# Segment sums in two tails: one of eight one-hots on ScalarE, GpSimd's additions in halves

## What was changed

In both tails, from the second set of the tail on, the second one-hot of every fourth step is made by ScalarE, as Relu(1 - Square(rel - node)), while VectorE makes the other seven of a set. TensorE waits for both ahead of such a step. GpSimd adds the first two and the last two of the four column groups of each step in instructions of their own; each waits for the same half of the step before. The first turn of the tail's loops is written out ahead of them.

```diff
@@ -233,6 +233,7 @@
 
         moved = {1: work[:, 0:8 * Q * R].rearrange("p (k q r) -> p k q r", q=Q, r=R),
                  3: work[:, 3072:3072 + 8 * Q * R].rearrange("p (k q r) -> p k q r", q=Q, r=R)}
+        square = {k: work[:, o + 8 * Q * R:o + 8 * Q * R + WIN // 2].bitcast(BF16) for k, o in ((1, 0), (3, 3072))}
 
 
         bank = [ctx.enter_context(nc.psum_tensor(f"bank{i}", [P, 512], F32)) for i in range(8)]
@@ -247,7 +248,7 @@
         x1_t x1_tc hsp hs_out hs_acc x1m p3_clear o_sc o_v o_neg o_t o_y o_z o_st o_mv o_ln o_inv o_cen o_out""".split()
         S = {n: sem("s_" + n) for n in names}
 
-        ph = [{n: sem(f"s_{n}_{p}") for n in "rows_ready hi mid_in mid parts_ready built mm moved added".split()} for p in (1, 3)]
+        ph = [{n: sem(f"s_{n}_{p}") for n in "rows_ready hi mid_in mid parts_ready built built_act squared mm moved added_low added".split()} for p in (1, 3)]
         for p, k in zip(ph, (1, 3)):
             p["k"] = k
             p["stored"] = [sem(f"s_rows_stored{u}_{k}") for u in range(2)]
@@ -529,10 +530,26 @@
 
             def late_adds(p):
 
-                with pool.Fori(EARLY // 2, SETS // 2) as i:
+                cols = R if p is ph[0] else D
+
+                def two_sets(i):
                     for v in range(2):
                         for n in range(4):
-                            add(pool, nc.gpsimd, p, 8 * i + 4 * v + n, "moved", moved[p["k"]][:, 4 * v + n])
+                            k = 8 * i + 4 * v + n
+                            pool.wait_ge(p["moved"], k + 1 - 4 * EARLY)
+                            w = pool.value_load(at(wtab[0:1, :], k), min_val=0, max_val=NW - 1)
+                            a = acc[:, bass.ds(w, 1), :, 0:cols].rearrange("p w q r -> p (w q) r")
+                            sums = moved[p["k"]][:, 4 * v + n]
+                            if isinstance(k, int) and k == 4 * EARLY:
+                                pool.wait_ge(p["added"], k)
+                            else:
+                                pool.wait_ge(p["added_low"], k - 4 * EARLY)
+                            nc.gpsimd.tensor_tensor(a[:, 0:2], a[:, 0:2], sums[:, 0:2, 0:cols], ALU.add).then_inc(p["added_low"], 1)
+                            pool.wait_ge(p["added"], k)
+                            nc.gpsimd.tensor_tensor(a[:, 2:4], a[:, 2:4], sums[:, 2:4, 0:cols], ALU.add).then_inc(p["added"], 1)
+                two_sets(EARLY // 2)
+                with pool.Fori(EARLY // 2 + 1, SETS // 2) as i:
+                    two_sets(i)
             late_adds(ph[0])
 
 
@@ -698,10 +715,19 @@
                             k = 8 * i + 4 * v + n
                             act.wait_ge(p["mm"], k + 1)
                             act.wait_ge(p["added"], k - 7)
+                            if n == 0 and not (isinstance(i, int) and i == EARLY // 2 and v == 0):
+                                act.wait_ge(p["built_act"], 2 * i + v - EARLY)
                             nc.scalar.activation(moved[p["k"]][:, 4 * v + n, :, 0:cols], uslot(n, v, True)[:, :, 0:cols], ACT.Copy).then_inc(p["moved"], 1)
                             if n % 2 and not last:
                                 load_step(act, p, k + 8, n, v)
-                with act.Fori(EARLY // 2, FIX_TURN) as i:
+                        if not (last and v):
+                            k = 8 * i + 4 * v + 7
+                            nc.scalar.activation(square[p["k"]], node_of16[:, :], ACT.Square, scale=-1.0,
+                                                 bias=at(rel[:, 1, :], k)).then_inc(p["squared"], 1)
+                            act.wait_ge(p["squared"], 2 * i + v + 1 - EARLY)
+                            nc.scalar.activation(onehot[:, 3, 1, :], square[p["k"]], ACT.Relu, scale=-1.0, bias=1.0).then_inc(p["built_act"], 1)
+                two_sets(EARLY // 2, False)
+                with act.Fori(EARLY // 2 + 1, FIX_TURN) as i:
                     two_sets(i, False)
                 if p is ph[0]:
                     act.wait_ge(S["fix_q"], 1)
@@ -946,14 +972,21 @@
 
                 return [st for n in range(4) for st in ((lag + 1, add_step(p, n), 2, EARLY), (lag, build(p, n), 2, EARLY))]
 
+            def late_set(p, s):
+
+                for n in range(4):
+                    dve.wait_ge(p["mm"], 4 * s + n - 3)
+                    for t in range(1 if n == 3 and not (isinstance(s, int) and s == EARLY) else 2):
+                        last = V.tensor_scalar(onehot[:, n, t, :], node_of16[:, :], at(rel[:, t, :], 4 * s + n), None, ALU.is_equal)
+                    last.then_inc(p["built"], 1)
+
             def late_sets(p, first_set, last_set):
 
+                if first_set == EARLY:
+                    late_set(p, EARLY)
+                    first_set += 1
                 with dve.Fori(first_set, last_set) as s:
-                    for n in range(4):
-                        dve.wait_ge(p["mm"], 4 * s + n - 3)
-                        for t in range(2):
-                            last = V.tensor_scalar(onehot[:, n, t, :], node_of16[:, :], at(rel[:, t, :], 4 * s + n), None, ALU.is_equal)
-                        last.then_inc(p["built"], 1)
+                    late_set(p, s)
 
             def after_high(p, r, t):
 
@@ -1177,6 +1210,8 @@
                     k = 4 * s + n
                     pe.wait_ge(p["steprow"][4 * v + n], 16 * (i + 1))
                     pe.wait_ge(p["built"], k + 1)
+                    if alone and n == 3 and not (isinstance(s, int) and s == EARLY):
+                        pe.wait_ge(p["built_act"], s - EARLY)
                     if alone and not (isinstance(s, int) and s < EARLY + 2):
                         pe.wait_ge(p["moved"], k - 7 - 4 * EARLY)
                     elif alone and s == EARLY + 1:
```

## What the kernel has to compute

```python
# layer 0: softmax over the edges of one target, then the weighted sum
m = node_feats[src] + edge_feats
a = exp(m - seg_max[dst]) / segment_sum(ex, dst)[dst]
agg = segment_sum(m * a, dst, num_segments=N)
out = relu(agg @ W.T + b) + node_feats
# layer 1: normalised messages of edges and self loops
msg = h[src] * norm[:, None]
out = segment_sum(msg, dst, num_segments=N) + bias
```

## The kernel as it stood

| | before |
|---|---|
| median of 3 runs | 1678.97 us |
| profiled execution, its own time | 1684.56 us |
| its span in the profile | 1682.8 us |
| mean granted TensorE clock | 0.821 |
| busy: PE, weight loads, DVE | 1070.0, 867.2, 1268.8 us |
| busy: ACT, POOL | 898.5, 1198.5 us |
| one-hots of the tails, DVE (L955) | 416 instructions, 200.1 us |
| moves of the tails, ACT (L701) | 208 instructions, 77.8 us |
| additions of the tails, POOL (L312) | 208 instructions, 168.5 us |

### One profiled run, no edit

How to read it: one execution, slowest core, us unless ns; L and a number is a source line. 1 busy time by engine, 2 the same in 40 slices (tenths; PEclk the granted TensorE clock), 3 DMA queues, 4 the chain that set the end, 5 groups by cost and what they waited for, 6 DMA issues and landing times.

```text
span 1682.8 us, 57793 instructions
## 1 busy us (share of the span) xinstructions
PE 1070.0 (64%) x16277; PEld 867.2 (52%) x16277; DVE 1268.8 (75%) x3956; ACT 898.5 (53%) x2771; POOL 1198.5 (71%) x1249
## 2 busy tenths in 40 slices
PE   4658777777877788755521444554444568967775
PEld 2446666666666687654421444554444558842211
DVE  5468999999999999899962455555455559949998
ACT  1676766667666523388853233333333323348885
POOL 5766777777776057777777777777777746768886
PEclk9777987878888899999975666667666679979998
DMA  2244555555555343367743444444444434324453
GB/s 58 46 107 114 131 129 123 125 119 126 126 126 124 102 112 94 92 219 259 253 168 84 102 103 103 105 105 105 110 106 102 112 97 106 101 68 147 154 156 124
DMA packets 277278, 203.83 MB, mean 121 GB/s; under 512 B 93712, under 2 KB 245732, under 8 KB 277190
## 3 DMA queue, kind: packets, MB, share of 16 engines
q1 hardware_dynamic: 236398, 166.08, 34.4%
q0 software_dynamic: 25280, 25.74, 8.5%
q10 hardware_dynamic: 15512, 10.94, 2.4%
HBM read 124.53 MB, written 77.73 MB: 120 GB/s over the span
## 4 chain that ended last, share of the span: by engine, by line
DVE 27%; POOL 27%; issue 23%; PE 8%; ACT 5%; DVEq 4%; DMA 3%; POOLq 1%; ACTq 1%; SPq 1%
POOL work L575 22%; POOL acc L312 5%; DVE work L990 3%; DVE work L1112 3%; DVE work L1068 3%; PE bank L1195 3%; DVEq L307 2%; PE bank L1236 2%; DVE onehot L934 2%; DVE work L1001 2%; DVE work L1117 2%; DVE work L1073 2%; DVE work L1127 2%; DVE bank L991 2%; DVE work L982 2%
## 5 line engine op out<-in xcount | busy, mean ns | idle before, releaser
L1195 PE MATMUL bank<-steprow,onehot 128*128 128x65 bf16 (+1 forms) x14208 | 585.9, 207 | 317.3 <-DVE onehot L934 293.1
L1195 PEld LDWEIGHTS bank<-steprow,onehot 128*128 128x128 bf16 x14208 | 558.1, 107 | 344.7 <-DVE acc L312 187.5
L575 POOL DMA_INDIRECT work<-hs_dram,idx_now x392 | 380.1, 970 | 123.7 <-issue 119.2
L525 POOL DMA_INDIRECT work<-in_x,idx_now x360 | 354.6, 985 | 129.3 <-issue 111.4
L762 ACT ACTIVATE work<-work,ewe 128x64 f32<-128x64 f32 x392 | 98.9, 335 | 310.4 <-DMA work<-hs_dram,idx_now 310.4
L312 POOL TENSOR_TENSOR acc<-acc,work 128x260 f32 (+1 forms) x208 | 168.5, 810 | 133.1 <-issue 86.7
L934 DVE TENSOR_SCALAR onehot<-node_of,rel 128x512 bf16<-128x512 bf16 x768 | 251.0, 368 | 0.0
L962 DVE TENSOR_TENSOR work<-work 128x520 f32<-128x520 f32 x98 | 67.4, 688 | 223.0 <-ACT work L638 223.0
L312 DVE TENSOR_TENSOR acc<-acc,bank 128x260 f32 (+1 forms) x384 | 160.4, 418 | 57.8 <-issue 48.5
L955 DVE TENSOR_SCALAR onehot<-node_of,rel 128x512 bf16<-128x512 bf16 x416 | 200.1, 558 | 2.0 <-PE bank L1195 1.5
L701 ACT ACTIVATE work<-bank 128x260 f32<-128x260 f32 (+1 forms) x208 | 77.8, 385 | 158.5 <-PE bank L1195 109.8
(11 more groups left out here) (211 smaller groups left out, 1956.2 us busy)
## 6 DMA issues: line engine op xcount, KB each, us to landing
steprow<-rows_dram SPq DMA_DIRECT2D x488, 97.5 KB, 2.0
rows_dram<-work SPq DMA_DIRECT2D x98, 390.0 KB
x_dram<-work SPq DMA_DIRECT2D x49, 256.0 KB, 2.9
hs_dram<-work SPq DMA_DIRECT2D x49, 256.0 KB, 3.1
work<-x_dram SPq DMA_DIRECT2D x49, 256.0 KB, 2.9
work<-in_ef SPq DMA_DIRECT2D x97, 128.0 KB
work<-in_x SPq DMA_DIRECT2D x48, 256.0 KB, 2.9
out<-work SPq DMA_DIRECT2D x48, 256.0 KB, 3.0
```

What stands on the lines that cost most here:

```text
L525: nc.gpsimd.indirect_dma_start(g1[u][:, o:o + D], None, x[:, :], bass.IndirectOffsetOnAxis(ap=table[:, n0 + n:n0 + n + 1], axis=0)).then_i ...
L575: nc.gpsimd.indirect_dma_start(g3[u][:, n * D:(n + 1) * D], None, hs_d[:, :], bass.IndirectOffsetOnAxis(ap=idx_now[u][:, n:n + 1], axis=0) ...
L1195: last = T.matmul(u[:, q, 0:cols], onehot[:, n, t, q * P:(q + 1) * P], steprow[:, 4 * v + n, t, part, 0:cols], start=(t == 0 and part == 0 ...
```

## Measured

The edit cost 1.1% of the run time.

The changed kernel takes 1697.82 us (median of 4 runs, 1693.94 to 1699.91) against 1678.35 us: the ratio is 1.0112, with an interval of 1.0091 to 1.0133. It is slower by 19.5 us, a third of the 57 us forecast.

The account below looks back on a forecast made before the run. ScalarE was to become the tails' bound: 3.64 us a set plus 1.60 for Square, Relu and waits, 5.24 against 4.0 to 4.1. Over 50 sets, 50 x 1.15 = 57 us more: 1736 us, between 1708 and 1760 us.

Parts of the forecast that it names:

- The mechanism: In the tails, gaps around ScalarE's loads are its queue's work, so ScalarE becomes the bound by throughput: 5.24 us a set.
- The rival: ScalarE's 0.99 us gaps are mostly waiting, Square and Relu fit in, halves run at 0.92 us: 1662 us; faster 5%.
- ScalarE's need before the addition: In a tail, moves and load gaps hold ScalarE 1.82 us a pair of steps, 3.64 us a set of four.
- forecast excess of 1.15 us a set: ScalarE's 5.24 us a set against 4.0 to 4.1; over 50 sets in two tails, 57 us.
- two self waits: On ScalarE, Relu waits for Square and the next move for Relu, about 0.18 us each, 0.36 us a set.
- The pace before: Tail steps end every 1.00 us, 4.0 to 4.1 us a set, bound by GpSimd's additions and self waits.
- GpSimd's halves: Split additions in the tails: 0.46 to 0.57 us each, 0.92 to 1.15 us a step, no gain to speak of.
- VectorE's relief: VectorE loses one of eight one-hots a tail set, about 0.4 to 0.5 us; TensorE gains nothing from it.
- GpSimd's own chain: In the tails, 0.18 us self wait plus 0.82 us addition alone make the 1.00 us step; VectorE and TensorE close behind.
- the first theory behind it: Written for the early Square: ScalarE's throughput sets the time, so the order changes nothing, 1695 to 1701 us.

## Looking back

### Why the direction was right and the size wrong

**The main cause.** The changed kernel is 19.5 us slower (1678.35 to 1697.82 us) because ScalarE, which looks 60% idle in a tail, isn't: between its moves its queue issues loads, and Square and Relu bring what it has to get through from about 3.0 us a set of four steps to 4.44 us, above the 4.1 us at which GpSimd had set the pace. Three measurements carry this. Without Square and Relu, and all else as in the change, the kernel took 1676.56 us (ratio to the kernel before 0.9984). With ScalarE's one-hot but whole additions it took 1693.49 us (1.0090). And with Square and Relu kept but one of ScalarE's two loads a set left out, it took 1681.26 us (1.0022). One profiled execution of each says the same: the additions of the two tails take 213.5 us before, 229.6 with the change and 227.6 with ScalarE's one-hot and whole additions, but only 214.3 without Square and Relu and 215.8 without the one load.

**The mechanism, right.** The prediction said that the gaps around the loads are work of ScalarE's queue and that ScalarE would become the bound. The trace after shows moves, loads, Square and Relu end to end, with TensorE waiting 1.2 us a set for Relu. The rival, that the gaps are mostly waiting and the time falls to 1662 us, fails on the rows: from the issue of a load to the next move pass 0.54 us in the kernel before (1442.45 to 1442.99) and in the changed one (1448.98 to 1449.52), where ScalarE is the bound.

**The size, wrong: ScalarE's need before the addition.** Forecast were 1736 us, between 1708 and 1760 us. The step that failed is "a pair of steps holds ScalarE for 0.83 + 0.99 = 1.82 us of 2.00", two moves and the gap around one load. Both numbers were read in a kernel in which GpSimd held ScalarE up. Once ScalarE is the bound, two moves take 0.66 us and the gap around a load 0.82 to 0.89 us, so a pair takes 1.47 to 1.55 us and a set 3.02 us, not 3.64. The 0.83 us had waiting in it: the second of the two moves came late. The 0.99 us had none, but they follow a move that ran alone, as here in the kernel before:

```profile
1443.59 0.38 ACT L701 ACTIVATE work<-bank 128x256 f32<-128x256 f32 x1 [0.22 <-PE bank L1195]
1444.43 0.35 ACTq L321 DMA_DIRECT2D steprow<-rows_dram  x1
```

The issue of the load comes 0.46 us after the end of this move, and 0.33 to 0.35 us after the end of two moves that run back to back in the changed kernel, since the queue is at the load while the second of them runs. There was 1.1 us of room in a set of 4.1 us, and the prediction saw 0.4 to 0.5. Of the forecast excess of 1.15 us a set, 0.6 us was this error.

**The smaller terms.** Square and Relu were priced at 0.62 us each and 0.36 us for two self waits, 1.60 us in all; they measured 0.722 and 0.629 us with gaps of about 0.03 us, 1.42 us. GpSimd's 0.18 us for waiting on itself doesn't hold for ScalarE. The Trainium skill, "ScalarE: Activation LUTs", in the section "What ACT_TABLE_LOAD costs", gives 280 ns + 0.833 ns an element for an activation with a bias from memory and 186 ns + 0.833 ns with an immediate one, with neighbours overlapping by about 93 ns; for 512 elements those are estimates of 707 and 613 ns, and the trace agrees within 3%. The overlap also agrees: two moves of 0.38 us back to back end after 0.66 us. The pace before was taken as 4.0 to 4.1 us a set and was 4.13 (eight steps in 8.27 us, the pause at the loop's turn included). With the measured terms the sum is 50 x (4.44 - 4.13) = 16 us, as much as the additions of the two tails stretched; the other 3.5 us between the medians stay open.

**GpSimd's halves, about right.** The prediction had 0.92 to 1.15 us a step and no gain to speak of. With the halves alone a step took 0.96 us and eight steps 8.23 us with the loop's turn, against 8.27. That kernel took 1674.21 us against 1679.37, but its tails were no shorter: their additions took 215.9 us, before 213.5. So the 5 us aren't shown to come from the tails, and their cause stays open.

**VectorE's relief, sized at nothing, was worth 6 to 7 us when it was free.** With one of eight one-hots left out, whole additions and nothing on ScalarE, the kernel took 1670.53 us against 1677.79 (ratio 0.9966). The additions of the two tails took 208.6 us, before 213.5. GpSimd was busy with them as long as before (168.4 and 168.5 us; but for one addition of 2.29 us it would be 1.5 us less), but it waited 6.0 us for ScalarE's moves where it had waited 10.5. So GpSimd's own chain didn't set the pace alone, as the prediction had it. VectorE, busy throughout, held it up as well; on what path its one-hots delayed the moves isn't shown. With the additions in halves the relief brought nothing: with seven one-hots the kernel took 1676.56 us, with eight 1674.21 us. Why not stays open.

**GpSimd and VectorE in each other's way.** In the kernel before an addition takes 0.82 to 0.83 us beside most one-hots and 0.73 us beside an idle VectorE. A one-hot takes at most 0.36 us where no addition runs, and 0.69 to 0.91 us in half of the cases where one does. The Trainium skill, "SBUF — State Buffer", in the section "Who interferes with whom", says that GpSimd shares a pair of SBUF ports with VectorE, held by one of them for a whole instruction while the other is blocked, and that VectorE's tensor-scalar instruction can be one that takes it. The trace agrees that the two slow each other, and the long one-hots fit a wait for an addition's end, but an addition grows by only 0.1 us.

**The order of ScalarE's instructions matters too.** With Square issued after the second move of a set instead of after the fourth, the same instructions took 1679.11 us (ratio 1.0011): the queue prepares the next load while Square runs, and a set falls from 4.44 to 3.86 us. Neither the prediction nor the first theory behind it had this. That a chain of latency (Relu, TensorE's step, its move, a load, Square) set the time instead is ruled out for the bulk of the loss: a load that isn't on that chain, left out, gave 16 us back. With that load left out the chain does show, as a wait of 0.21 us of a move for TensorE, and it is 3.88 us long, under the 4.44 of the changed kernel.

### What to carry to other kernels

Before work is put on an engine that looks idle, count what its queue does in the gaps, register reads and transfers that it issues among it, and read that cost in a stretch where this engine is itself the bound; moves and gaps read elsewhere hold waiting for others, or miss what the queue does beside a running instruction. If the work must go there, put it ahead of something that the queue has to prepare, and don't let the next instruction wait on it at once. And splitting an instruction to hide a wait of 0.18 us pays only if a half costs little more than half.

### What the runs showed of the hardware beside this

In the kernel before GpSimd's additions took 0.72 to 0.73 us at best for 256 and 260 elements a partition, and the halves 0.45 us at best for 128 and 130. By an estimate from these, about 0.18 us of each is fixed: as much as the wait that the split hides. ScalarE waited about 0.03 us between Square and the Relu that depends on it, GpSimd 0.18 us between an addition and the next.
